# Layer norm of the first eleven row tiles moved from the experts' stage into the cross attention

### Which function is being tuned?

```python
x = x + attention(layernorm(x), band of 64)
x = x + cross_attention(layernorm(x), ctx, mask)        # 16 heads, 1444 context rows; this sum is x2 below
x = x + experts(layernorm(x))

def layernorm(x):  return (x - mean(x)) / sqrt(var(x) + 1e-5)
def experts(x):
    gates = softmax(top2(x @ Wg))                       # 16 experts, two per token
    y = sum over e of gates[e] * (silu(x @ W1[e] + b1[e]) * (x @ W11[e] + b11[e]) @ W2[e] + b2[e])
    return y + silu(x @ Ws1 + bs1) * (x @ Ws11 + bs11) @ Ws2 + bs2
```

### What was edited?

Row tiles 0 to 10 are loaded from DRAM into `nat`, the tile that held the context of the sequence in work and is no longer needed once the last one is split; three loads (tiles 0 to 3, 4 to 7, 8 to 10) are issued by SyncE in the last full period. VectorE normalises them in place in the empty prep slots of that period, with GpSimd's power in two pieces. The experts' block loads, normalises and copies only tiles 11 and 12. VectorE's order there becomes: low half of group 0, norm of the last two tiles, split of the gate weights, low half of group 1, scaling of the last two tiles, low halves of groups 2 and 3. TensorE transposes groups 0 and 1 first, and groups 2 and 3 after the logits of group 0. The load of x2 into `y`, which the final sum needs, is issued behind the weights' loads. The slots for the experts' rows get a tile of their own (`slots_x`) instead of sharing `rows[0]`, and `rows[1]` becomes `again`. ScalarE's program is as before. The diff, cut to its core:

```diff
         banks = psum_banks(8, "banks")
         ident = keep("ident", [128, 128])
+        nat = keep("nat", [128, KT, D])
+        third = Third(nat, keep("mean_var", [128, TT, 2]), keep("st3", [128, 2, TT]), keep("minus_half3", [128, TT]))
         x1_dram = nc.dram_tensor("x1_dram", (NB, S, D), F32, kind="Internal").ap()
         n2hi_dram = nc.dram_tensor("n2hi_dram", (NB, D, S), F32, kind="Internal").ap()
...
+class Third:
+    EARLY = ((0, 4), (4, 8), (8, 11))
+    def __init__(self, nat, mean_var, st, minus_half):
+        self.mean_var, self.st, self.minus_half = mean_var, st, minus_half
+        self.rows = nat[:, :, :].rearrange("p a n -> p (a n)")[:, 0:11 * RW].rearrange("p (t n) -> p t n", t=11)
...
                     sp.dma_start(masks[n % MSLOTS][0:rows_of(t), :],
                                  mask[b, q0:q0 + nq, :].unsqueeze(1).to_broadcast([nq, H, SK]))\
                         .then_inc(mask_in[n % MSLOTS], 16)
+
+                def load_third(n):
+                    t0, t1 = Third.EARLY[n]
+                    sp.dma_start(third.rows[:, t0:t1, 0:D],
+                                 x2_dram[t0 * 128:t1 * 128, :].rearrange("(t p) d -> p t d", p=128)).then_inc(third_in, 16)
                 def clear(m):
...
                         if t == 9 and here(b, -1):
                             wait(sp, x2_ready, b, 1, 0)
                             sp.dma_start(x2_dram[(b - 1) * S:b * S, :], x1[1 - odd][:, :]).then_inc(x2_stored, 16)
+                        if t == 2 and b == NB - 1:
+                            wait(sp, ctx_split, NB, 4, 0)
+                            wait(sp, prep_ready, NB, PREP, 0)
+                            wait(sp, x2_stored, NB - 2, 16, 0)
+                            load_third(0)
+                            load_third(1)
+                        if t == 11 and b == NB - 1:
+                            wait(sp, x2_stored, NB - 1, 16, 0)
+                            load_third(2)
                     if here(b, 0) and here(b, 1):
...
                             if unit_of(b, j) is not None:
                                 unit_gpsimd(pool, w, unit_of(b, j), j // 5)
                             continue
+                        if kind == "prep" and b == NB - 1 and j in (3, 9):
+                            n, (t0, t1) = ((1, (0, 8)) if j == 3 else (2, (8, 11)))
+                            if n == 1:
+                                pool.memset(third.minus_half[:, :], -0.5).then_inc(third_std, 1)
+                                pool.wait_ge(third_std, 1)
+                            pool.wait_ge(third_var, n)
+                            pool.tensor_tensor(third.st[:, 1, t0:t1], third.st[:, 0, t0:t1], third.minus_half[:, t0:t1],
+                                               ALU.pow).then_inc(third_std, 1)
                         if not here(b, db):
                             continue
                         if kind == "bias":
...
             @block.vector
             def _(dve):
                 order = dve_order()
+                chain3 = Chain(dve, third_link)
+
+                def third_norm(j):
+
+                    def statistics(n):
+                        t0, t1 = Third.EARLY[n]
+                        dve.wait_ge(third_in, 32 if n < 2 else 48)
+                        for t in range(t0, t1):
+                            last = dve.bn_stats(moments[:, t % 8, :], third.rows[:, t, 0:D])
+                        chain3(last)
+
+                    def aggregate(t0, t1):
+                        for t in range(t0, t1):
+                            last = dve.bn_aggr(third.mean_var[:, t, :], moments[:, t % 8, :])
+                        chain3(last)
+                        dve.tensor_scalar(third.st[:, 0, t0:t1], third.mean_var[:, t0:t1, 1], EPS, None, ALU.add)\
+                            .then_inc(third_var, 1)
+
+                    def scale(t0, t1):
+                        for t in range(t0, t1):
+                            dve.tensor_scalar(third.rows[:, t, 0:D], third.rows[:, t, 0:D], third.mean_var[:, t, 0:1],
+                                              third.st[:, 1, t:t + 1], ALU.subtract, ALU.mult)
+
+                    if j == 0:
+                        wait(dve, q_split, NB, QROUNDS, 0)
+                    if j in (0, 1):
+                        statistics(j)
+                    elif j == 2:
+                        aggregate(0, 8)
+                    elif j in (5, 6):
+                        dve.wait_ge(third_std, 2)
+                        scale(4 * (j - 5), 4 * (j - 4))
+                    elif j == 8:
+                        statistics(2)
+                    elif j == 9:
+                        aggregate(8, 11)
+                    elif j == 10:
+                        dve.wait_ge(third_std, 3)
+                        scale(8, 11)
                 def emit(b, odd):
                     for _, kind, db, j in order:
...
                             if unit_of(b, r) is not None:
                                 unit_vector(dve, w, unit_of(b, r), stage, unit_bank(b, r))
                             continue
+                        if kind == "prep" and b == NB - 1:
+                            third_norm(j)
                         if not here(b, db):
                             continue
                         i = odd if db == 0 else 1 - odd
...
-        rows = pair("rows", [128, TT, RW])
-        st3, minus_half3 = sb("st3", [128, 2, TT]), sb("minus_half3", [128, TT])
-        moments, mean_var = sb("moments", [128, TT, 6]), sb("mean_var", [128, TT, 2])
+        again, slots_x = sb("again", [128, TT, RW]), sb("slots_x", [128, 4 * XSLOTS, RW])
+        last_rows = sb("last_rows", [128, TT - NEARLY, RW])
+        st3, minus_half3, mean_var = third.st, third.minus_half, third.mean_var
+        moments = sb("moments", [128, TT - NEARLY, 6])
+        parts0 = ((third.rows, slice(0, NEARLY)), (last_rows[:, :, :], slice(NEARLY, TT)))
+
+        def row(k, t):
+            if k:
+                return again[:, t, :]
+            return third.rows[:, t, :] if t < NEARLY else last_rows[:, t - NEARLY, :]
...
         with nc.Block() as block:
             @block.sync
             def _(sp):
-                for g in range(NTG - 1):
-                    sp.dma_start(y[:, TG[g], :], x2_dram[tcols(g), :].rearrange("(t p) d -> p t d", p=128))\
-                        .then_inc(e_x_in[g], 16)
-                sp.dma_start(y[0:LASTROWS, TT - 1, :], x2_dram[(TT - 1) * 128:NTOK, :])\
-                    .then_inc(e_x_in[NTG - 1], 16)
+                sp.dma_start(last_rows[:, 0, 0:D], x2_dram[NEARLY * 128:(TT - 1) * 128, :]).then_inc(e_x_in, 16)
+                sp.dma_start(last_rows[0:LASTROWS, 1, 0:D], x2_dram[(TT - 1) * 128:NTOK, :]).then_inc(e_x_in, 16)
                 def load(i, a, b, c):
                     wait(sp, split_done, 2 * (i - RAWS + 1))
...
                 for e in range(NE):
                     load(2 + e, W1[e], W11[e], W2[e])
+                for g in range(NTG - 1):
+                    sp.dma_start(y[:, TG[g], :], x2_dram[tcols(g), :].rearrange("(t p) d -> p t d", p=128))\
+                        .then_inc(e_y_in, 16)
+                sp.dma_start(y[0:LASTROWS, TT - 1, :], x2_dram[(TT - 1) * 128:NTOK, :]).then_inc(e_y_in, 16)
                 sp.wait_ge(scattered, 16 * 2 * TT)
                 for g in range(XG):
                     wait(sp, x_turned, g - XSLOTS + 1)
...
                 for n in range(2):
                     pool.memset(chosen[n][:, 0:8, :], 0.0).then_inc(e_consts, 1)
                     pool.memset(firsts[n][:, 0:9], 0.0).then_inc(e_consts, 1)
-                for g in range(NTG):
-                    pool.wait_ge(e_var, g + 1)
-                    if g == 0:
-                        pool.wait_ge(halves_made, 1)
-                    pool.tensor_tensor(st3[:, 1, TG[g]], st3[:, 0, TG[g]], minus_half3[:, TG[g]], ALU.pow)\
-                        .then_inc(e_std, 1)
-                for g in range(NTG):
-                    pool.wait_ge(e_normed, g + 1)
-                    pool.tensor_copy(rows[1][:, TG[g], 0:D], rows[0][:, TG[g], 0:D]).then_inc(rows_copied, 1)
+                pool.wait_ge(e_var, 1)
+                pool.tensor_tensor(st3[:, 1, NEARLY:], st3[:, 0, NEARLY:], minus_half3[:, NEARLY:], ALU.pow).then_inc(e_std, 1)
+                pool.tensor_copy(again[:, 0:NEARLY, 0:D], third.rows[:, :, 0:D]).then_inc(rows_copied, 1)
+                pool.wait_ge(e_normed, 1)
+                pool.tensor_copy(again[:, NEARLY:, 0:D], last_rows[:, :, 0:D]).then_inc(rows_copied, 1)
                 pool.wait_ge(xs_zeroed, 16 * CHUNKS)
-                pool.wait_ge(rows_copied, NTG)
-                pool.wait_ge(gates_set, 4)
+                pool.wait_ge(rows_copied, 2)
+                pool.wait_ge(gates_set, 6)
                 pool.wait_ge(pos_set, 1)
                 for t in range(TT):
                     n = 128 if t < TT - 1 else LASTROWS
                     for k in range(2):
```

(101 more changed lines are left out.)

### Where does the old version spend its time?

How to read it: one execution, slowest core, us unless ns; L and a number is a source line. 1 busy time by engine, 2 the same in 40 slices (tenths; PEclk the granted TensorE clock), 3 DMA queues, 4 the chain that set the end, 5 groups by cost and what they waited for, 6 DMA issues and landing times. The chain is left out here.

```text
span 1530.6 us, 29992 instructions
## 1 busy us (share of the span) xinstructions
PE 1433.1 (94%) x10532; PEld 1376.2 (90%) x10532; DVE 1133.3 (74%) x2773; ACT 881.7 (58%) x1663; POOL 988.2 (65%) x1127
## 2 busy tenths in 40 slices
PE   6899999999999999999999999999999999966796
PEld 5899999999999999999999999999999999955585
DVE  5687877777777868787778777777777786758565
ACT  3465666566665656565656665566656565616453
POOL 5675857676666757575757576766767675425564
PEclk9899999999999999999999999999999999967898
DMA  5111111121111111111111111211111101024322
GB/s 129 56 54 40 61 38 53 37 66 34 35 56 50 57 33 58 40 54 37 59 45 57 41 50 36 60 34 30 54 43 53 36 29 36 4 78 139 90 64 91
DMA packets 101021, 80.97 MB, mean 53 GB/s; under 512 B 16921, under 2 KB 99690, under 8 KB 100874
## 3 DMA queue, kind: packets, MB, share of 16 engines
q1 hardware_dynamic: 96138, 73.64, 16.2%
q0 software_dynamic: 2112, 4.29, 0.8%
q10 hardware_dynamic: 2624, 1.14, 0.3%
HBM read 67.89 MB, written 11.15 MB: 52 GB/s over the span
## 5 line engine op out<-in xcount | busy, mean ns | idle before, releaser
L1156 ACT CAST pT_hi<-banks 128x512 fp32r<-128x512 f32 (+1 forms) x672 | 362.6, 542 | 302.1 <-PE banks L1352 297.0
L1234 DVE TENSOR_TENSOR pT_lo<-banks,pT_hi 128x512 fp32r<-128x512 f32 (+1 forms) x576 | 360.3, 626 | 233.8 <-ACT pT_hi L1156 229.4
L1079 POOL TENSOR_SCALAR probs<-probs,row_inv 128x1408 f32<-128x1408 f32 x192 | 279.1, 1454 | 229.1 <-DVE row_inv L1226 229.1
L1352 PE MATMUL banks<-ident,probs 128*128 128x128 f32 (+1 forms) x2304 | 366.9, 275 | 21.0 <-DVE pT_lo L1234 9.7
L1056 POOL TENSOR_SCALAR bias<-mask,c_all 128x1444 f32<-128x1444 uint8 (+1 forms) x208 | 306.8, 1475 | 118.3 <-DVE nmax L1219 106.8
L1147 ACT ACTIVATE probs<-probs,nmax 128x1448 f32<-128x1448 f32 x192 | 289.8, 1509 | 72.7 <-DVE nmax L1219 72.4
L1376 PE MATMUL banks<-pT_hi,ctx_hi 128*128 128x256 f32 (+1 forms) x1056 | 325.5, 308 | 0.3 <-DVE ctxT_lo L1260 0.3
L1352 PEld LDWEIGHTS banks<-ident,probs 128*128 128x128 f32 (+1 forms) x2304 | 267.7, 140 | 42.7 <-DVE pT_lo L1234 25.4
L1376 PE MATMUL banks<-pT_hi,ctx_lo 128*128 128x256 f32 (+1 forms) x1056 | 301.5, 285 | 0.0
L1376 PE MATMUL banks<-pT_lo,ctx_hi 128*128 128x256 f32 (+1 forms) x1056 | 300.2, 284 | 0.0
L1334 PE MATMUL banks<-ctxT_hi,qh 128*128 128x362 f32 x832 | 240.5, 370 | 4.0 <-POOL ql L1116 4.0
(11 more groups left out here) (298 smaller groups left out, 2298.7 us busy)
## 6 DMA issues: line engine op xcount, KB each, us to landing
mask<-in_mask_BxSxS_bk SPq DMA_DIRECT2D x192, 180.5 KB
nat<-in_ctx SPq DMA_DIRECT2D x16, 704.0 KB
up_raw<-in_L_ffn_W SPq DMA_DIRECT2D x32, 128.0 KB, 2.5
xs_dram<-empty SPq DMA_DIRECT2D x20, 130.0 KB, 1.7
rows<-xs_dram SPq DMA_DIRECT2D x10, 260.0 KB, 2.9
down_raw<-in_L_ffn_W SPq DMA_DIRECT2D x16, 128.0 KB, 2.7
t_both<-yk_dram SPq DMA_DIRECT2D x3, 512.0 KB, 5.0
mask<-in_mask_BxSxS_bk SPq DMA_DIRECT2D x16, 90.2 KB
```

The costliest lines, as they stand in the source:

```text
L1079: pool.tensor_scalar(prob(j)[0:n, 0:FIRST], prob(j)[0:n, 0:FIRST], rinv[0:n, s:s + 1], 1.0, ALU.mult, ALU.mult)
L1156: act.copy(pT_hi[tslot(i, j)][:, 0:width], banks[:, T_BANK + j % 2, 0:width]).then_inc(turned_hi, 1)
L1234: dve.tensor_tensor(p_lo, turn, p_hi.bitcast(F32), ALU.subtract).then_inc(turned_lo, 1)
L1352: last = pe.transpose(banks[0:m, T_BANK + j % 2, at_col:at_col + 128], prob(t)[:, c0:c0 + m], ident[:, :])
```

### What were the times without the change?

| | |
|---|---|
| median of three runs | 1532.66 us (1531.88 to 1532.92) |
| profiled execution, its own time | 1532.47 us, span 1530.6 us |
| busy: TensorE, VectorE, GpSimd, ScalarE | 94%, 74%, 65%, 58% of the span |
| first instructions of the experts' block | 1350.5 us |
| gate logits done | 1373.8 us |
| places of the rows known (L1880) | 1386.9 us |
| scatter on GpSimd (L1677) | 1387.9 to 1426.1 us |
| end of the span | 1530.6 us |

### What did the forecast say?

A chain of short dependent steps from the barrier to the last gate matmul was taken to set the time: 4.0 us gained, less 0.7 stalls and 0.4 reload, net 2.9, giving 1529.8 us, range 1527.6 to 1532.2.

### Faster or slower?

The edit hardly moved the run time (-0.29%).

The change makes the kernel faster: median 1528.91 us (ten runs, 1525.62 to 1530.4) against 1532.79 us for the kernel before in the same rounds; the ratio is 0.9971, with a 95% interval of 0.9961 to 0.9981. The profiled execution has a span of 1525.5 us, against 1530.6.

The account below looks back on a forecast made before the run.

Parts of the forecast that it names:

- load and norm together off the chain: Start of experts' block: 11 of 13 norms and the large load leave the chain, which shrinks by less than all.
- 4.0 us off the chain: Experts' block, barrier to last gate matmul: matmuls end near 1369.8, about 4.0 us earlier, and everything behind moves with it.
- ten small loads for 6.47 us: Start of experts' block: ScalarE issues ten small loads first, busy until 1357.03, and only then copies the first transposed group.
- the 2.97 that the prediction had added up: Before the gate matmuls: copy 0.59, subtraction of group 0 with gate weights' split 1.48, norm of last two tiles about 0.9.
- 39 matmuls with five transposes between them: TensorE in the experts' block: gate matmuls take 8.48 us as before, plus five transposes, 1.33, between them.
- The shape of the chain: Experts' block: ScalarE's small loads, copy, subtraction of group 0, last two tiles' norm, gate weights' split, gate matmuls with transposes.
- 0.7 us of stalls in the last full period: Attention's last full period: norm pieces put into VectorE's gaps give back 0.7 us of the gain.
- 6 us of pieces: Last full period: about 6 us of norms, in pieces of up to 1 us, go into VectorE's gaps.
- 0.4 us for the reload beside the scatter: Scatter issued by GpSimd, on the path: the reload of x2 behind the weights gives back 0.4 us.

### Why was the prediction right, and where three of its steps were not?

The forecast was 1529.8 us, 2.9 below the measured start, with a range of 1527.6 to 1532.2; the kernel took 1528.91 us, 3.9 below the kernel before in the same rounds. The chances were 0.48 for a change within 0.2% and 0.46 for a larger gain; it came out 0.3% faster.

- **The main cause.** The kernel is faster because the experts' block no longer starts with a wait for x2 from DRAM, which was 4.43 us of the chain of waits. With the load kept early and the norm put back into the block, the attention's last period was as before (60.87 us against 60.86), the stage from the block's start to the copy of the logits took 19.22 us instead of 23.23, and the kernel 1529.58 us. With the load put back as well the stage took 22.44 and the kernel 1531.82 us (the kernel before took 1533.29 and 1533.35 in the rounds of these two). So the early load alone is worth 3.2 us of the stage and 2.2 us of the median. The prediction took load and norm together off the chain and didn't ask which of them pays.
- **Moving the norm bought nothing that the times show.** It shortens that stage by 2.40 us (19.22 to 16.82) and lengthens the attention's last period by 2.74 (60.86 to 63.60). The full change and the kernel with the norm left in the block have the same ratio to the kernel before, 0.997.
- **The step "4.0 us off the chain" was mis-sized: it measured 6.41.** The prediction took it that ScalarE is busy with its ten small loads for 6.47 us, as before. They took 4.65 us; that is 1.8 of the 2.4 us. The rest lies behind: from the end of the small loads to the first gate matmul it took 2.66 us instead of the 2.97 that the prediction had added up (the gate weights' cast alone took 0.17 instead of 0.59), and the 39 matmuls with five transposes between them took 9.48 instead of 9.81. The shape of the chain was as forecast: ScalarE's issues first, then copy, low half, two norms, gate weights, matmuls. That the reload of x2 had slowed the small loads was my first explanation; with the reload put back in front they took 5.02 us, and 5.03 and 5.07 in two kernels with it behind, so it is not the reason, and what is stays open. In those two kernels, which have the changed kernel's program in this stage, it took 17.20 and 17.24 us: 6.0 us off the chain is nearer the usual than 6.41.
- **The step "0.7 us of stalls in the last full period" was too small: it measured 2.74.** The prediction counted 6 us of pieces that fit into VectorE's gaps. The first three of eight pieces did fit: VectorE was 1.75 us later than in the kernel before when they were done, and 0.05 us later just ahead of the next piece. The scalings of tiles 0 to 7 did not. With statistics of the same plain length in place of all scalings the period took 62.30 us instead of 63.60, so 1.3 us came from the scalings being held behind GpSimd's instructions. Nor did the last three pieces, the norm of tiles 8 to 10, which stand among the steps of the period's last score tile: without them the period took 61.93 us, 1.67 less. The traces divide this into 0.85 us for their statistics and variances, where one addition on 128x3 took 0.70 us and ended with a GpSimd instruction, and 0.8 us for the scaling, which was not held. No run left out one of the two alone. The costs overlap a little (1.3 + 1.67 is more than 2.74).
- **"0.4 us for the reload beside the scatter"** did not show. The reload is issued when 23 of the scatter's 26 issues have begun, and the last four took 5.11 us with it beside them, 5.14 in the kernel before and 5.12 with the reload put back in front.
- The two large errors, 2.4 us too little gain and 2.0 us too little cost, have opposite signs. The total came out well because they cancel, which was luck, and not because the terms were right.

### What carries over to other kernels?

At a block boundary, ask first which wait opens the chain: here a load whose data was mostly ready long before was worth more than the arithmetic behind it (3.2 us of the stage against 2.4), and issuing it early cost the attention nothing (60.87 us against 60.86). Work that is moved into another stage's gaps needs those gaps where it lands: before moving norms into a stretch where TensorE is full, look at what stands beside each piece and what the engine must deliver next. Move the load and the work in separate steps, and time each.

### What did the runs show of the hardware?

A VectorE scaling of a 128x128 fp32 tile from SBUF to SBUF, with two column scalars, that begins while GpSimd works on a long row waits here until that GpSimd instruction has ended. Usually it shows 0.34 us; the longest of the eleven shows 1.10 us, in the rows of its line in the changed kernel:

```profile
L1242 DVE TENSOR_SCALAR nat<-nat,mean_var,st x11: 334/337/1101, 1307.2 to 1326.6; 128x128 f32<-128x128 f32 x11
```

(duration in ns, min/median/max). Two groups of four tiles were held: they began at 1307.24 and 1310.31, within GpSimd instructions on 128x1444 and 128x1408 that ended at 1308.06 and 1311.34, and ended 0.84 and 0.91 us after these. The third group, three tiles at 1326.07 beside an idle GpSimd, took 0.85 us. Statistics put in the same places stay between 0.273 and 0.284 us:

```profile
L1243 DVE BATCH_NORM_STATS2 qf<-nat x14: 273/276/284, 1306.9 to 1325.0; 128x6 f32<-128x128 f32 x14
```

The same hold shows in the experts' block, where GpSimd's copy of eleven tiles ended at 1361.48 and the scaling of two tiles 0.33 us after it:

```profile
1360.12 1.36 POOL L1745 COPY again<-nat 128x1408 f32<-128x1408 f32 x1
```

```profile
1360.19 1.62 DVE L1874 TENSOR_SCALAR last_rows<-last_rows,mean_var,st 128x128 f32<-128x128 f32 x2
```

GpSimd's power on 128x4 held none of them, though it takes 1.0 us. With the norm put back into the block the second of two powers ran from 1354.02 to 1355.04, four scalings began within it, and none of them took more than 0.35 us:

```profile
1353.02 2.03 POOL L1729 TENSOR_TENSOR st<-st,minus_half 128x4 f32<-128x4 f32 x2
```

```profile
1354.09 1.12 DVE L1893 TENSOR_SCALAR nat<-nat,mean_var,st 128x128 f32<-128x128 f32 x4 [0.36 <-POOL st L1729]
```

The Trainium skill, page "SBUF — State Buffer", section "Who interferes with whom", says that VectorE and GpSimd share one pair of ports, that whichever issues first has it for its whole instruction, and that tensor_scalar is among the operations that can take it. The trace agrees for GpSimd's two long tensor_scalar instructions and its copy, behind which the scalings ended as above. It differs for the power: four scalings that began within its 1.0 us took 0.34 to 0.35 us each.
